# Two mask buffers, and the next unit's segment sums, exponentials and mask first in each engine's unit

## The edit

The mask gets a second buffer, so the mask of unit u+1 waits for the chunk of unit u-1 and no longer for that of unit u. In each engine's unit the pieces for unit u+1 move ahead: on TensorE both segment sums stand before the projection; on ScalarE the Exp table, the exponentials and the Silu table stand before the draining of the projection and a late tile's SiLU, and the Silu table is loaded in every such unit; on VectorE the mask follows the clamp directly, before skip, gate and state. The load of the decays goes to the head of the queue's unit.

```diff
-        m_t = sb("m_t", [P, HH, P])
+        m_t = sb("m_t", [P, 2, HH, P])
@@ queue, unit u
+                    if not (is_last(g) and u + 1 == UNITS):
+                        load_eb(g, u + 1)
                     for t in gates:
                         store_gate(t)
                     if not (is_last(g) and u + 2 >= UNITS):
                         load_seg(g, u + 2) if u + 2 < UNITS else load_seg(g + 1, u + 2 - UNITS)
                     load_gate(g, u)
-                    if not (is_last(g) and u + 1 == UNITS):
-                        load_eb(g, u + 1)
@@ ScalarE, unit u
                     for t in early_split(g, u):
                         split_hi(t)
+                    if more:
+                        act.preload_act_table(ACT.Exp)
+                        seg_exp(g, u + 1)
+                        act.preload_act_table(ACT.Silu)
                     if now:
                         from_psum(now[0], 0)
                     for t in late(g, u):
...
                         if now[0].conv:
                             tap0(now[0])
-                    if more:
-                        act.preload_act_table(ACT.Exp)
-                        seg_exp(g, u + 1)
-                    if now:
-                        act.preload_act_table(ACT.Silu)
@@ VectorE, mask
-                ge(dve, s_yd, U)
+                ge(dve, s_yd, U - 1)
...
-                    dve.scalar_tensor_tensor(out=m_t[:, b * 4:b * 4 + 4],
+                    dve.scalar_tensor_tensor(out=m_t[:, u % 2, b * 4:b * 4 + 4],
@@ VectorE, unit u
+                    if u == UNITS - 1 and not is_last(g):
+                        take_over(g_cur, g_nx, s_m, unit(g, UNITS).times(2), s_xbv, At(g, 20, 2 * (6 + 6)))
+                        dve.wait_ge(s_bc, 5 * g + 6)
                     if not (is_last(g) and u == UNITS - 1):
                         decayed_c(g, u + 1)
                         clamp(g, u + 1)
+                        masked(g, u + 1)
                     add_skip(g, u)
                     gate_of(g, u)
                     next_state(g, u)
                     before = conv_before(g, u)
                     for t in before:
                         take_xb(t, 0)
-                    if u == UNITS - 1 and not is_last(g):
-                        take_over(g_cur, g_nx, s_m, unit(g, UNITS).times(2), s_xbv, At(g, 20, 2 * (6 + 6)))
-                        dve.wait_ge(s_bc, 5 * g + 6)
-                    if not (is_last(g) and u == UNITS - 1):
-                        masked(g, u + 1)
                     for t in before:
                         take_xb(t, 1)
@@ TensorE, chunk and unit u
-                        ins = pe.matmul(p_y[HD * j:HD * j + HD, t], xdt[:, 2 * t + j], m_t[:, 2 * t + j],
+                        ins = pe.matmul(p_y[HD * j:HD * j + HD, t], xdt[:, 2 * t + j], m_t[:, u % 2, 2 * t + j],
...
+                    if more:
+                        segment(g, u + 1, 0)
+                        segment(g, u + 1, 1)
                     if now:
                         project(now[0], 0)
-                    if more:
-                        segment(g, u + 1, 0)
-                    if now:
                         project(now[0], 1)
-                    if more:
-                        segment(g, u + 1, 1)
                     chunk(g, u)
```

## The program it belongs to

```python
proj = hidden_states @ in_proj_w.T               # gate, x, B, C and dt
hBC  = silu(conv1d(hBC, conv_w) + conv_b)        # 4 taps
Lmat = exp(segment_sum(A * dt))                  # per head, 128 x 128 in a chunk
Gm   = einsum('bclhn,bcshn->bclsh', C, B)
M    = Gm * Lmat                                 # the mask below
Y_diag = einsum('bclsh,bcshp->bclhp', M, x * dt)
Y_off  = einsum('bclhn,bchpn->bclhp', C, states) * exp(A_cumsum)
y = (Y_diag + Y_off + D * x) ; y = rmsnorm(y) * norm_w * silu(gate)
return y @ out_proj_w.T
```

## The kernel as it stood

| | |
|---|---|
| time, median of 3 runs | 1936.42 us (1936.15 to 1938.93) |
| the profiled execution | 1933.78 us, span 1932.1 us, granted clock 0.969 |
| busy, TensorE / VectorE / GpSimd / ScalarE | 92% / 73% / 63% / 61% |
| chain that ended last | PE 44%, DVE 17%, DMA 9%, issue 9%, ACT 3% |
| of it, DMA of the decays / of the gate's store | 5% / 4% |
| VectorE idle before scaling the decays, put down to their load | 307.6 us |

### Its profile

How to read it: one execution, slowest core, us unless ns; L and a number is a source line. 1 busy time by engine, 2 the same in 40 slices (tenths; PEclk the granted TensorE clock), 3 DMA queues, 4 the chain that set the end, 5 groups by cost and what they waited for, 6 DMA issues and landing times.

```text
span 1932.1 us, 33203 instructions
## 1 busy us (share of the span) xinstructions
PE 1771.9 (92%) x10372; PEld 1336.4 (69%) x10372; DVE 1410.5 (73%) x1590; ACT 1170.0 (61%) x1528; POOL 1216.9 (63%) x1238
## 2 busy tenths in 40 slices
PE   6789999899989999899998999989998999989895
PEld 5566767677766767667676777767676676767664
DVE  7767795877767776677958777687765878597654
ACT  4366665666655666566656665666665666566542
POOL 5327675677646765476755766567754766567563
PEclk9899999999998999999999999999999999999998
DMA  3335434453434444354343444454443544445331
GB/s 111 104 105 179 143 123 144 137 161 126 144 119 158 146 135 138 118 178 139 128 144 120 159 141 133 126 165 147 136 138 118 169 127 139 134 138 186 121 134 70
DMA packets 214931, 264.78 MB, mean 137 GB/s; under 512 B 17377, under 2 KB 153697, under 8 KB 214724
## 3 DMA queue, kind: packets, MB, share of 16 engines
q1 hardware_dynamic: 214724, 262.28, 42.5%
HBM read 190.01 MB, written 72.22 MB: 136 GB/s over the span
## 4 chain that ended last, share of the span: by engine, by line
PE 44%; DVE 17%; DMA 9%; issue 9%; ACT 3%; POOL 2%; SPq 2%; DVEq 1%; ACTq 0%; POOLq 0%
PE pa L1220 20%; PE p_out L1220 9%; DVE cv L960 7%; DMA eb<-e_d 5%; DMA sgx_d<-sg_out 4%; PE p_st L1287 3%; PE p_y L1271 3%; DVE wo_lo L1048 3%; PE p_y L1275 3%; PE p_xb L1244 2%; PE p_seg L1255 1%; DVE m_t L989 1%; PE p_xb L1220 1%; DVE p_seg L999 1%; DVE sgx_in L1017 1%
## 5 line engine op out<-in xcount | busy, mean ns | idle before, releaser
L1220 PE MATMUL pa<-xn_hi,w_hi 128*128 128x512 f32 x1160 | 493.7, 426 | 30.4 <-issue 17.6
L1220 PE MATMUL pa<-xn_lo,w_hi 128*128 128x512 f32 x1160 | 462.2, 398 | 0.0
L1220 PE MATMUL pa<-xn_hi,w_lo 128*128 128x512 f32 x1160 | 462.1, 398 | 0.0
L960 DVE SCALAR_TENSOR_TENSOR cv<-raw,w_par,cv 128x1023 f32<-128x1023 f32 (+2 forms) x240 | 372.3, 1551 | 67.0 <-ACT cv L769 58.4
L1009 DVE TENSOR_TENSOR eb<-eb,c_cur 128x1024 f32<-128x1024 f32 x112 | 166.4, 1485 | 307.8 <-DMA eb<-e_d 307.6
L602 POOL TENSOR_TENSOR w_lo<-w_raw,w_hi 128x512 fp32r<-128x512 f32 x144 | 199.4, 1385 | 243.9 <-DVE cv L960 143.8
L649 POOL TENSOR_TENSOR yg_lo<-yg,yg_hi 128x512 fp32r<-128x512 f32 x128 | 180.2, 1408 | 250.4 <-ACT yg_hi L800 250.4
L1220 PEld LDWEIGHTS pa<-xn_hi,w_hi 128*128 128x128 f32 x1160 | 221.9, 191 | 81.5 <-issue 27.1
L1220 PE MATMUL p_out<-wo_hi,yg_hi 128*128 128x512 f32 x512 | 238.0, 465 | 43.7 <-DVE wo_lo L1048 37.6
L1220 PEld LDWEIGHTS pa<-xn_hi,w_lo 128*128 128x128 f32 x1160 | 220.4, 190 | 53.7
L1220 PEld LDWEIGHTS pa<-xn_lo,w_hi 128*128 128x128 f32 x1160 | 221.0, 191 | 47.1 <-issue 0.2
(11 more groups left out here) (201 smaller groups left out, 3303.5 us busy)
## 6 DMA issues: line engine op xcount, KB each, us to landing
sgx_in<-sgx_d SPq DMA_DIRECT2D x128, 512.0 KB, 3.7
eb<-e_d SPq DMA_DIRECT2D x112, 512.0 KB, 4.6
w_raw<-w_in SPq DMA_DIRECT2D x145, 260.0 KB, 4.1
sgx_d<-sg_out SPq DMA_DIRECT2D x68, 512.0 KB, 3.9
sgx_d<-cv SPq DMA_DIRECT2D x60, 512.0 KB, 3.7
wo_raw<-w_out SPq DMA_DIRECT2D x16, 1032.0 KB, 8.0
acc<-hidden SPq DMA_DIRECT2D x4, 512.0 KB, 5.4
seg_r<-seg_d SPq DMA_DIRECT2D x128, 6.0 KB
```

Source lines behind the costliest of these rows:

```text
L960: dve.scalar_tensor_tensor(out=cv[:, j:L], in0=raw[:, 0:L - j], scalar=w_par[:, t.slot, 3 - j:4 - j], in1=cv[:, j:L], op0=ALU.mult, op1=AL ...
L1220: ins = pe.matmul(out, a, b, start=first and i == 0, stop=last and i == n - 1)
```

## Timing with the edit

Slower: a run takes 2.1% more time than it did.

| | before | after |
|---|---|---|
| median of the runs on one chip, us | 1937.68 (1936.15 to 1951.25) | 1981.06 (1979.63 to 1981.74) |
| ratio of after to before | | 1.0207, 95% interval 1.0161 to 1.0253 |
| span of the profiled execution, granted clock | 1932.1 us, 0.969 | 1979.9 us, 0.956 |
| busy, TensorE / VectorE | 1771.9 / 1410.5 us | 1772.7 / 1402.7 us |

The account below looks back on a forecast made before the run. TensorE, busy 92% of the span, was taken as the bound. Costs of 24 and 22 us less returns of 15 and 5 us summed to +26 us, for a forecast of 1962 us, range 1925 to 2000.

Parts of the forecast that it names:

- Direction and total: Whole kernel: +26 us, to 1962 us; slower 0.68, within 0.2% 0.10, faster by over 0.2% 0.22.
- 24 us in some 48 gate units: Gate units: first copy, behind the mask, reaches TensorE's second transpose late; about 0.5 us lost in each, 24 us.
- 22 us for the late tile's SiLU: Late-tile unit, ScalarE: SiLU about 4.6 us later with 1.9 us slack; 2.7 us lost in 8 groups, 22 us.
- 15 us returned at the output weights' split: Taps ahead of the output weights' split end 1.27 us earlier; over 12 TensorE waits this returns 15 us.
- 5 us for the earlier load of the decays: Half-groups' starts: earlier decays' load returns perhaps 5 us; most of VectorE's 307 us of waiting is slack.
- The alternative that the prediction named: Half-groups' starts: removing load waits gives back 20 to 25 us, about 1913 us; faster by over 0.2% given 0.22.

## Afterwards

### Why the prediction was right in direction, and which of its terms were wrong

The main cause of the slowdown is the mask's new place on VectorE. It makes skip, gate, state and the copy of the first transposes wait for ScalarE's exponentials in every unit (170.9 us of VectorE's time, 10.3 before), and TensorE's second transposes wait for that copy. Putting the mask alone back behind the copy took the ratio from 1.0207 to 0.9985. The second cause is ScalarE's exponentials ahead of the SiLU of a late tile (the second tile that a unit projects, once in a group): moving that SiLU alone in front of them took the ratio to 1.0048, both moves together to 0.9893. Against them stands the earlier load of the decays, which alone made the kernel before faster, 0.9755. The other parts without it, that is, the kernel after with that load alone put back to its old place, took 1.0865. So the load is worth more in the new order (6.6 points of the ratio) than in the old one (2.45).

Time from the state's product on TensorE in one unit to that in the next one that has it, us, medians of the middle groups, worked out from the start times in the traces:

| | before | after | mask back | mask back, late SiLU first | before, early load alone |
|---|---|---|---|---|---|
| plain gate unit | 12.68 | 13.1 | 12.66 | 12.65 | 12.67 |
| from the unit with the late tile | 12.69 | 17.26 | 15.7 | 12.66 | 12.68 |
| over a group's end (two units) | 30.3 | 33.1 | 28.5 | 28.3 | 27.0 |

Point by point:

- **Direction and total.** The forecast was +26 us (1962 us); measured was 1981.06 us, 43 us above before and inside the range of 1925 to 2000 us. That the total came this near is in part luck: the terms did not come out so, and errors of both signs partly cancelled.
- **24 us in some 48 gate units, 0.5 us each, because the first copy comes late behind the mask.** The mechanism is right and the place wrong. Of the six gate units of a group with such a copy, two got 0.4 us longer and two 0.1 to 0.2 us, some 9 us in all groups. Elsewhere the same late copy made TensorE wait far longer, which the forecast did not go through. Behind the split of the output weights it waited 3.0 us in most groups' second unit and mostly 3.8 us in the tenth, in place of the waits for the split itself. In a group's last unit it waited 2.58 us.
- **Missed: the end of a group.** There the late copy holds up the last transposes, directly ahead of the jump back to the loop's head. TensorE then idles for 4.4 to 5.9 us at each of five back edges (3.2 to 4.0 before) on top of the 2.58 us; with the mask put back it was 3.6 us on average and no 2.58 us. The seven stretches over a group's end took 219.7 us together after, 201.3 before and 190.3 with the mask put back: most of what that one move gave back lies there. That the jump's cost is hidden only by work already queued is a reading of these rows; no run isolated it.
- **22 us for the late tile's SiLU (4.6 us later, 2.7 us of it on TensorE).** Right, but for the count: the SiLU came 4.7 us later, with 2.83 us of waiting in most groups; it does so in seven groups, not eight, as the last one projects nothing in its second half. The profiled span fell by 21 us when that SiLU was moved ahead. On the load of the Exp table that stands in front of the exponentials, the Trainium skill, "ScalarE: Activation LUTs", under "What ACT_TABLE_LOAD costs", gives about 1283 ns for the load and about 1380 ns more of draining for each switch to a different set of functions. The trace agrees on the first (1.28 us) and shows no second part here: the load begins at 871.61, 0.02 us behind the rounding of weights ahead of it, and the exponentials start at 872.90, 0.01 us after its end.
- **15 us returned at the output weights' split, as the convolution's taps ahead of it end earlier.** The waits fell even more, from 37.6 to 5.7 us, but nothing was returned (the two stretches of a group with a split took 292 us in all groups together, 289 before): in the same units the copies behind the mask were late, and the waits for the copies of x and B rose by 32.2 and 23.8 us. A wait that is taken away gives time back only when the next one on the same chain is not later by as much.
- **5 us for the earlier load of the decays, as most of VectorE's 307 us of waiting for it was called slack.** This is the term that failed by most: alone it was worth 2.45% of 1950 us, 48 us. The waits reach TensorE where VectorE has no slack, at the ends and starts of the groups and halves (30.3 to 27.0 us over a group's end, 19.0 to 15.5 us from a group's tenth unit to its eleventh), and their place there, not their share of the total, is what counts. The alternative that the prediction named, a gain of 20 to 25 us from that load, had the right mechanism and half its size; it stayed below the costs of the mask and the SiLU.

After a long wait the clock that TensorE is granted can be lower for some us, which adds to the loss. TensorE of after around the wait of 3.77 us that ends at 953.96: columns are stretch, length, busy time and instructions, granted clock, share of the DMA engines, GB/s.

```profile
946.00:950.00 4.00, 4.00 (x18) 1.00 0.00 0
954.00:958.00 4.00, 3.78 (x12) 0.57 0.31 89
958.00:970.00 12.00, 11.95 (x83) 1.00 0.50 171
```

Granted 0.57 of 2.4 GHz means that much of those 4 us ran at 1.2 GHz; the whole span shows 0.956 against 0.969.

Left open is what the segment sums ahead of the projection and the exponentials ahead of the drains cost by themselves: with the mask put back and the late SiLU first the ratio is 0.9893, and with the early load alone 0.9755; the 1.4% between them belong to those orders and the second mask buffer together, and 30.8 us of waits for the mask in front of the segment sums point to the first. They were not tried apart.

### What to carry to other kernels

Moving a piece ahead in an in-order engine moves everything behind it onto whatever that piece waits for; go through the units with extra work (a split, a late tile, the end of a loop) and not only the plain ones, since the slack is used up there first. A large wait that looks like slack in the total may still end the chain in a few places: an early issue of a load that depends on little is a change to try by itself. When several moves come in one change, take them apart; here one part alone gained 2.45%, and the others without it lost 8.65%.

### What the runs showed of the hardware

TensorE's idle time at the back edge of the hardware loop was 3.2 to 4.0 us before, in five places, with the wait put to "issue", and 4.4 to 5.9 us after, where the unit's last transposes were held up just ahead of it. The Trainium skill, "Advanced Engine Details and Errata", under "Control Flow Timing", gives some 51 ns for a branch and 108 ns with a comparison. The idle time at a back edge of this loop before, with all that goes with it on TensorE, was about 30 times the second figure or more. It did not appear where the loop is entered or left.
